# Latent projections and attention in one program, with the last chunk's projections placed among the first score maxima

### What does this kernel compute?

```python
Q = (hs @ q_w + q_b).reshape(B, S, H, HD).transpose(0, 2, 1, 3)
K = (hs @ k_w + k_b).reshape(B, S, H, KPH).transpose(0, 2, 1, 3)
V = (hs @ v_w + v_b).reshape(B, S, H, KPH).transpose(0, 2, 1, 3)
scores = jnp.einsum('bhsk,bhtk->bhst', Q[..., :KPH], K) / math.sqrt(KPH)
attn = jax.nn.softmax(scores, axis=-1)
ao = jnp.einsum('bhst,bhtv->bhsv', attn, V)
```

### Which lines change?

The function of the projections becomes a class whose pieces the attention's own engine programs call, so the barrier between them goes. The transposes, the products and the values take banks of PSUM that the attention owns. The inverse root moves from a ScalarE square root to a GpSimd power, four tiles at a time, and ScalarE instead of VectorE moves q and k out of PSUM with their biases. SyncE issues the stores of chunks 0 and 1, the loads of groups 0 and 1, and then the stores of chunks 2 and 3. On TensorE the products of chunk 3 stand behind the first three items of maxima; on VectorE the values of chunk 3 are placed before item 3, the rest of the split is taken before item 5 and the low parts before item 8 (BETWEEN). ScalarE no longer waits for the last stores before its exponentials.

```diff
@@ -530,153 +530,173 @@
             sp.dma_start(self.vb[64 * n:64 * (n + 1), :], vb.partition_broadcast(64)).then_inc(self.w_in, 16)
 
-def phase_qkv(nc, X, stats, W, ident, identb, B, qkd):
...
+class Projections:
+    def __init__(self, m, X, stats, W, B, ident, identb, room, spare, ps_s, ps_m, ps_o, qkd):
+        self.X, self.stats, self.W, self.B, self.ident, self.identb, self.qkd = X, stats, W, B, ident, identb, qkd
+        self.ps_s, self.ps_m, self.ps_o = ps_s, ps_m, ps_o
+        size = 2 * 2 * CHUNK
+        parts = PARTS * size // 2
+        self.part = room[:, 0:parts].bitcast(BF16).rearrange("p (s n a c) -> p s n a c", s=2, n=2, a=PARTS)
+        self.xn = room[:, parts:parts + size].rearrange("p (s t d) -> p s t d", s=2, t=4)
+        self.xT = room[:, parts + size:parts + 2 * size].rearrange("p (s k c) -> p s k c", s=2, k=KD)
+        self.full = spare.rearrange("p (s n) c -> p s n c", s=2)
+        self.mv = m.sb("mv", [P, TILES, 2])
+        self.root, self.rstd = m.sb("root", [P, TILES]), m.sb("rstd", [P, TILES])
+        self.minus_half, self.qb = m.sb("minus_half", [P, 4]), m.sb("qb", [P, 1])
+        self.half_set, self.qb_scaled = m.sem("half_set"), m.sem("qb_scaled")
+        self.s_aggr, self.s_var, self.s_rstd = m.sem("s_aggr"), m.sem("s_var"), m.sem("s_rstd")
+        self.normed, self.turned, self.xT_in = m.sem("normed"), m.sem("turned"), m.sem("xT_in")
+        self.qk_made, self.v_made, self.qk_full, self.v_placed = (m.sem("qk_made"), m.sem("v_made"), m.sem("qk_full"),
+                                                                  m.sem("v_placed"))
+        self.split_hi, self.rest1, self.split_mid, self.split_lo = (m.sem("split_hi"), m.sem("rest1"), m.sem("split_mid"),
+                                                                    m.sem("split_lo"))
+        self.residual = m.sem("residual")
+        self.scale = float(HD) ** -0.5
+    def bank_of(self, c, n):
+        return self.ps_m[:, c, n, :] if c < 2 else (self.ps_s[:, 2, :], self.ps_o[:, :])[n]
+    def values_bank(self, c):
+        return self.ps_o if c < 2 else self.ps_s[:, 0, :]
+    def store(self, sp, c):
+        s, b, at = c % 2, c // 2, (c % 2) * CHUNK
+        sp.wait_ge(self.split_lo, 2 * c + 2)
+        for n in range(2):
+            sp.dma_start(self.qkd[n, :, b * P:(b + 1) * P, at:at + CHUNK].rearrange("a p n -> p a n"),
+                         self.part[:, s, n, :, :]).then_inc(self.B.stored[s], 16)
+    def turn(self, pe, c):
+        pe.wait_ge(self.normed, c + 1)
+        if c:
+            pe.wait_ge(self.xT_in, c)
+        if c == 3:
+            pe.wait_ge(self.v_placed, 3)
+        for t in range(4):
+            for k in range(KD):
+                mm = pe.transpose(self.ps_s[:, k, t * P:(t + 1) * P], self.xn[:, c % 2, t, k * P:(k + 1) * P], self.ident[:, :])
+        mm.then_inc(self.turned, 1)
+    def products(self, pe, c):
+        pe.wait_ge(self.xT_in, c + 1)
+        if c == 2:
+            pe.wait_ge(self.v_placed, 2)
+        if c == 3:
+            pe.wait_ge(self.qk_full, 6)
+        for n in range(2):
+            for k in range(KD):
+                mm = pe.matmul(self.bank_of(c, n), self.W.w[:, n, k, :], self.xT[:, c % 2, k, :], start=k == 0, stop=k == KD - 1)
+        mm.then_inc(self.qk_made, 1)
+    def value_products(self, pe, c):
+        if c == 1:
+            pe.wait_ge(self.v_placed, 1)
+        for t in range(4):
+            for k in range(KD):
+                mm = pe.matmul(self.values_bank(c)[:, t * P:(t + 1) * P], self.xT[:, c % 2, k, t * P:(t + 1) * P],
+                               self.W.w[:, 2, k, :], start=k == 0, stop=k == KD - 1)
+        mm.then_inc(self.v_made, 1)
+    def aggregate(self, dve, c):
+        for t in range(4 * c, 4 * c + 4):
+            dve.bn_aggr(self.mv[:, t, :], self.stats[:, t, :]).then_inc(self.s_aggr, 1)
+    def norm(self, dve, c):
+        dve.wait_ge(self.s_aggr, 4 * c + 4)
+        dve.wait_ge(self.s_rstd, c + 1)
+        if c >= 2:
+            dve.wait_ge(self.turned, c - 1)
+            dve.wait_ge(self.residual, c - 1)
+        for t in range(4):
+            n = 4 * c + t
+            ins = dve.tensor_scalar(self.xn[:, c % 2, t, :], self.X[:, n, :], self.mv[:, n, 0:1], self.rstd[:, n:n + 1],
+                                    ALU.subtract, ALU.mult)
+        ins.then_inc(self.normed, 1)
+    def place_values(self, dve, c):
+        b = c // 2
+        dve.wait_ge(self.v_made, c + 1)
+        for t in range(4):
+            ins = dve.tensor_tensor(self.B.V[:, b * GROUP:(b + 1) * GROUP, (c % 2) * 4 + t, :],
+                                    self.values_bank(c)[:, t * P:(t + 1) * P].rearrange("p (g n) -> p g n", g=GROUP),
+                                    self.W.vb[:, :].rearrange("p (g n) -> p g n", g=GROUP), ALU.add)
+        ins.then_inc(self.v_placed, 1)
+    def rest(self, dve, c):
+        s = c % 2
+        dve.wait_ge(self.split_hi, c + 1)
+        dve.tensor_tensor(self.full[:, s, :, :], self.full[:, s, :, :], self.part[:, s, :, 0, :], ALU.subtract).then_inc(self.rest1, 1)
+    def low_parts(self, dve, c):
+        s = c % 2
+        dve.wait_ge(self.split_mid, c + 1)
+        for n in range(2):
+            dve.tensor_tensor(self.part[:, s, n, 2, :], self.full[:, s, n, :], self.part[:, s, n, 1, :],
+                              ALU.subtract).then_inc(self.split_lo, 1)
+    def inverse_roots(self, pool, c):
+        t = slice(4 * c, 4 * c + 4)
+        pool.wait_ge(self.s_aggr, 4 * c + 4)
+        pool.tensor_scalar(self.root[:, t], self.mv[:, t, 1], EPS, None, ALU.add).then_inc(self.s_var, 1)
+        pool.wait_ge(self.s_var, c + 1)
+        pool.tensor_tensor(self.rstd[:, t], self.root[:, t], self.minus_half[:, :], ALU.pow).then_inc(self.s_rstd, 1)
+    def add_rows(self, pool, c):
+        pool.wait_ge(self.normed, c + 1)
+        for t in range(4):
+            n = 4 * c + t
+            ins = pool.tensor_tensor(self.X[:, n, :], self.X[:, n, :], self.xn[:, c % 2, t, :], ALU.add)
+        ins.then_inc(self.residual, 1)
+    def take_turned(self, act, c):
+        act.wait_ge(self.turned, c + 1)
+        if c >= 2:
+            act.wait_ge(self.v_made, c - 1)
+        act.activation(self.xT[:, c % 2, :, :], self.ps_s[:, 0:2, :], ACT.Copy).then_inc(self.xT_in, 1)
+    def fill(self, act, c):
+        s = c % 2
+        act.wait_ge(self.qk_made, c + 1)
+        if c == 0:
+            act.wait_ge(self.qb_scaled, 1)
+        if c >= 2:
+            act.wait_ge(self.split_lo, 2 * (c - 1))
+        act.activation(self.full[:, s, 0, :], self.bank_of(c, 0), ACT.Identity, bias=self.qb[:, :], scale=self.scale).then_inc(self.qk_full, 1)
+        act.activation(self.full[:, s, 1, :], self.bank_of(c, 1), ACT.Identity, bias=self.W.kb[:, :]).then_inc(self.qk_full, 1)
+    def high_parts(self, act, c):
+        s = c % 2
+        act.wait_ge(self.qk_full, 2 * c + 2)
+        if c >= 2:
+            act.wait_ge(self.B.stored[s], 32 * (c // 2))
+        act.activation(self.part[:, s, :, 0, :], self.full[:, s, :, :], ACT.Copy).then_inc(self.split_hi, 1)
+    def mid_parts(self, act, c):
+        s = c % 2
+        act.wait_ge(self.rest1, c + 1)
+        act.activation(self.part[:, s, :, 1, :], self.full[:, s, :, :], ACT.Copy).then_inc(self.split_mid, 1)
 
 
@@ -687,6 +707,7 @@
 BEFORE_TURN = 4
 TURN_AFTER = 5
 SUM_LAG = 2
+BETWEEN = (3, 5, 8)
 E_SLOTS = 3
 STEPS = UNITS * GROUP + 1
 
@@ -708,7 +729,7 @@
         eng.wait_ge(sem, n)
 
 
-def phase_attention(nc, prefetch, ident, identb, B, qkd, aon, aod):
+def phase_attention(nc, X, stats, prefetch, ident, identb, W, B, room, qkd, aon, aod):
 
 
 
@@ -733,8 +754,10 @@
         item_made, item_read = m.sem("item_made"), m.sem("item_read")
         m_max, m_hi, m_mid, m_parts = m.sem("m_max"), m.sem("m_hi"), m.sem("m_mid"), m.sem("m_parts")
         step_made, step_read, summed, sums_out = m.sem("step_made"), m.sem("step_read"), m.sem("summed"), m.sem("sums_out")
+        identb_in = m.sem("identb_in")
         stored = [m.sem(f"stored{n}") for n in range(SLOTS)]
         OST = GROUP + 1
+        T = Projections(Scope(nc, ctx, "qkv"), X, stats, W, B, ident, identb, room, e[:, 0, :, :], ps_s, ps_m, ps_o, qkd)
 
         def item(i):
 
@@ -761,7 +784,14 @@
                     sp.dma_start(aon[g * GROWS + j * HD:g * GROWS + (j + 1) * HD, at],
                                  o[32 * j:32 * j + HD, s % SLOTS, :]).then_inc(stored[s % SLOTS], 16)
 
+            T.store(sp, 0)
+            T.store(sp, 1)
+            for n in range(2):
+                sp.wait_ge(B.stored[n], B.all_stored // 2)
+            B.load(sp, qkd, 0)
             B.load(sp, qkd, 1)
+            T.store(sp, 2)
+            T.store(sp, 3)
             for s in range(STAGES):
                 maxima(s)
                 if s >= 2:
@@ -769,6 +799,7 @@
                 if s == 4:
                     for n in range(2):
                         sp.wait_ge(B.stored[n], B.all_stored)
```

(73 more changed lines are left out.)

### Where does the old version spend its time?

One profiled execution on the slowest core, in us unless ns is written; L12 is line 12 of the kernel. 1 busy time (PEld: TensorE's weight loads), 2 busy tenths in 40 slices (PEclk: granted clock), 3 DMA queues, 4 the chain that ended last, 5 costly groups with the idle time before them and its releaser, 6 DMA issues. The chain is left out here.

```text
span 963.8 us, 18576 instructions
## 1 busy us (share of the span) xinstructions
PE 798.5 (83%) x6443; PEld 466.7 (48%) x6443; DVE 691.9 (72%) x1066; ACT 572.1 (59%) x1222; POOL 270.7 (28%) x371
## 2 busy tenths in 40 slices
PE   6999775589999999999976679999937688777774
PEld 6788553012222222222225569999935567534443
DVE  4588555989999999999604813253229899888894
ACT  1433222079999999999980345554413465568894
POOL 8333242000000000000000045565324445544440
PEclk9999977579999999999995789999975699986798
DMA  6000002100000100132227622222135000000000
GB/s 195 1 0 0 1 33 94 70 18 29 31 21 25 33 26 22 28 97 64 72 80 233 213 64 72 72 67 78 56 123 143 1 1 0 1 1 9 15 33 34
DMA packets 42751, 51.90 MB, mean 54 GB/s; under 512 B 8088, under 2 KB 33944, under 8 KB 42544
## 3 DMA queue, kind: packets, MB, share of 16 engines
q1 hardware_dynamic: 38928, 40.65, 14.1%
q0 software_dynamic: 3744, 10.23, 3.5%
HBM read 36.90 MB, written 13.77 MB: 53 GB/s over the span
## 5 line engine op out<-in xcount | busy, mean ns | idle before, releaser
L866 DVE TENSOR_REDUCE att_mh<-att_ps_m 128x2 f32<-128x1024 f32 x256 | 294.9, 1220 | 15.6 <-PE att_ps_m L794 15.4
L920 ACT ACTIVATE att_e<-att_ps_s 128x512 f32<-128x512 f32 x512 | 277.1, 596 | 19.4 <-PE att_ps_s L813 11.0
L829 PE MATMUL att_ps_o<-att_e,attn_v 128*32 128x256 f32 x2048 | 163.6, 393 | 6.7 <-ACT att_o L908 6.7
L794 PE MATMUL att_ps_m<-attn_k,attn_q 48*128 48x512 bf16 x512 | 104.7, 406 | 22.7 <-DVE att_mh L866 11.7
L813 PE MATMUL att_ps_s<-attn_q,attn_k 51*128 51x512 bf16 x512 | 101.4, 392 | 8.8 <-ACT att_e L920 7.8
L829 PEld LDWEIGHTS att_ps_o<-att_e,attn_v 128*32 128x32 f32 x2048 | 41.2, 108 | 111.3 <-issue 54.7
L877 POOL CAST att_mp<-att_mf 128x16 bf16<-128x16 f32 x16 | 3.1, 196 | 288.1 <-DVE att_mf L859 288.1
L813 PEld LDWEIGHTS att_ps_s<-attn_q,attn_k 51*128 51x128 bf16 x512 | 25.0, 93 | 116.2 <-ACT att_e L920 109.4
L1274 PE MATMUL moe_banks<-moe_mla 128*128 128x128 f32 x624 | 77.2, 278 | 1.5 <-ACT moe_num L1335 1.5
L1476 DVE TENSOR_TENSOR moe_num<-moe_banks,rw_b 128x256 f32<-128x256 f32 x39 | 16.6, 425 | 84.5 <-PE moe_banks L1284 81.8
L1274 PEld LDWEIGHTS moe_banks<-moe_mla 128*128 128x128 f32 x624 | 73.8, 194 | 2.2 <-issue 1.7
(11 more groups left out here) (264 smaller groups left out, 1390.7 us busy)
## 6 DMA issues: line engine op xcount, KB each, us to landing
rw_w<-w_dram SPq DMA_DIRECT2D x8, 512.0 KB, 4.1
moe_w<-w_dram SPq DMA_DIRECT2D x8, 512.0 KB
rw_w<-moe_results SPq DMA_DIRECT2D x8, 512.0 KB, 9.2
qk_parts<-qkv_part SPq DMA_DIRECT2D x8, 384.0 KB, 3.2
X<-x_dram SPq DMA_DIRECT2D x4, 512.0 KB, 8.6
moe_rows<-moe_mla SPq DMA_DIRECT2D x4, 512.0 KB, 2.9
out_dram<-X SPq DMA_DIRECT2D x8, 256.0 KB, 2.1
attn_q<-qk_parts SPq DMA_DIRECT2D x32, 48.0 KB
```

What stands on the lines that cost most here:

```text
L794: mm = pe.matmul(ps_m[:, i % 2, side, :], q[rows, s, c, t * P:(t + 1) * P], k[rows, g, c, half * 512:(half + 1) * 512], start=True, stop=True)
L829: mm = pe.matmul(ps_o[32 * j:32 * (j + 1), at], v[:, s // 2 % SLOTS, w, j, :], e[:, u % E_SLOTS, j, at], start=w == part == 0, stop=w == U ...
L866: dve.tensor_reduce(mh[:, s % 2, half, :, c, t], ps_m[:, i % 2, :, :], AX.X, ALU.max).then_inc(item_read, 1)
L920: act.activation(e[:, u % E_SLOTS, j, :], ps_s[:, n % BANKS, :], ACT.Exp).then_inc(step_read, 1)
```

### What were the times without the change?

| | |
|---|---|
| median of 3 runs | 967.43 us (965.17 to 970.07) |
| profiled execution | 965.55 us, span 963.8 us |
| busy share of the span | PE 83%, DVE 72%, ACT 59%, POOL 28% |
| maxima, L866 (DVE) | 256, 294.9 us busy, 1220 ns each |
| exponentials, L920 (ACT) | 512, 277.1 us busy, 596 ns each |
| first normalisation statistics combined (L109) | at 117.83 us |
| first load of group 0 issued (L507) | at 152.66 us |
| first maximum read (L866) | at 169.76 us |
| first exponential (L920) | at 197.31 us |
| last maximum read | at 474.1 us |

### What did the forecast say?

The prediction took VectorE's maxima to bound the kernel from the first item on. Its terms, 10 - 2.4 - 1.3 = 6.3 us slower, gave 967.4 + 6.3 = 973.7; predicted 973.5 us, range 966 to 979.

### What happened to the run time?

Slower: a run takes 0.81% more time than it did.

The changed kernel takes 975.16 us (974.33 to 975.78, median of 4) against 967.17 us (965.17 to 970.07) in the same comparison: the ratio is 1.0081, with a 95% interval of 1.0058 to 1.0105, so it is slower by 8.0 us. The profiled execution took 974.33 us, its span 972.5 us.

What follows compares the result with a forecast made beforehand.

Steps and rivals of the forecast that it cites:

- What bounds it: VectorE's maxima, from the first item on: time lost or won before the first exponential should reach the end; VectorE busy 224.01 of 230 us.
- What the last chunk (chunk 3) adds among the maxima: Chunk 3's work, now in the chain of maxima after the loads: about 10 us more before the first exponential.
- The split: Chunk 3 among the maxima: VectorE stalls about 6 us; its own pieces take 0.88, 1.23 and some 1.3 us.
- Half clock: TensorE, chunk 3's products and values after item 2: most at half speed after idling over 10 us, 8 us in all.
- The first item 2.4 us sooner: Start of the maxima: first item at about 166.7, having waited for the barrier until 169.11; 2.4 us won.
- chunks 0 and 1 were to be ready 1 us sooner: Projections ahead of the loads: shorter inverse root chain and earlier second normalisation, about 1 us won.
- The table load, 1.3 us: ScalarE before the first exponential: without a square root the exponential's table stays loaded, 1.3 us won.
- The way to the other side: Dense products lift TensorE's clock through the first exponentials: 7.5 us for 10, 4 us back, time about 967; faster 0.14.

### Why was the prediction right, and where it missed?

The main cause, shown: the last chunk's projections were moved out of an idle stretch into the chain of score maxima. Before, they ran while SyncE was still issuing the loads of the first head group. After, TensorE makes them behind the third item (an item is one tile of scores, of which VectorE takes the maxima). VectorE, which has only 1.7 us of items left to read, idles 6.2 us and then does 3.1 us of work of its own. With nothing changed but the last chunk put ahead of the first item, the kernel took 965.4 us (967.8 for the kernel before, timed beside it) against 975.2 (967.2 beside it). So the placement costs 9.8 us and accounts for all of the measured loss of 8.0 us.

**What bounds it: right.** The forecast was that a delay of the first exponential reaches the end, since VectorE is busy 224 of 230 us in the steady stretch. The first exponential came 7.5 us later, the last stage's maxima 7.2 us later, and the time rose by 8.0 us.

**What the last chunk (chunk 3) adds among the maxima: right, 10 forecast, 9.4 measured.** From the first item read to the first exponential the changed kernel takes 35.68 us, and 26.25 us with the last chunk ahead. The split came out as said: about 6 us of stall (6.3 measured, by moving TensorE's part alone ahead) and some 3.4 us of VectorE's pieces (3.1).

**Half clock: right, and not the cause in the main.** The forecast was about 8 us for products and values of the last chunk; they took 170.97 to 178.81, 7.8 us, after TensorE had idled 17 us but for the first maxima. The first four products took 3.78 us and the next four 2.48; the values took 1.95 us, as at full clock. With TensorE kept busy with useless transposes until the first item, the granted clock was 1.00, the products and values took 5.5 us, the stall fell from 6.20 to 3.64 us and the kernel took 973.2 us. So the clock is worth 2.6 us in the trace (about 2 in the time, which is hardly clear of the spread), and the order of the work the rest. The Trainium skill says in "TensorE: Matmul & The Clock Gate", in the part on the clock gate, that the clock has two states, half and full, set by how busy TensorE has been lately. By that rule the first matmuls after a long wait for loads run at half rate; the trace agrees: four 128x512 matmuls took 3.78 us at 0.50 and 1.98 us at 1.00.

**The first item 2.4 us sooner: wrong, 0.6 us measured.** This is the step that failed: the matmuls of the first item were put at 166.7 and came at 168.51, against 169.11 before. Two terms were wrong. First, chunks 0 and 1 were to be ready 1 us sooner by the GpSimd inverse root and the earlier second normalisation, and so the loads; the first load was issued 0.2 us later (152.85 against 152.66). Before, the table load of the square root ran beside the statistics and the square root itself took 0.22 us:

```profile
117.80 1.28 ACT L661 ACT_TABLE_LOAD   x1 [6.72 <-PEq L54]
...
119.24 0.22 ACT L661 ACTIVATE qkv_root<-qkv_root 128x16 f32<-128x16 f32 x1 [0.16 <-DVE qkv_root L111]
```

After, the power takes 1.04 us for 4 numbers a partition, and the first norm starts at 119.87 against 119.78:

```profile
117.84 0.64 DVE L614 BATCH_NORM_AGGREGATE qkv_mv<-stats 128x2 f32<-128x6 f32 x8 [0.97 <-PEq L54]
118.39 0.23 POOL L657 TENSOR_SCALAR qkv_root<-qkv_mv 128x4 f32<-128x4 f32 x1 [0.49 <-DVE qkv_mv L614]
118.70 1.04 POOL L659 TENSOR_TENSOR qkv_rstd<-qkv_root,qkv_minus_half 128x4 f32<-128x4 f32 x1
...
119.87 1.38 DVE L625 TENSOR_SCALAR rw_w<-X,qkv_mv,qkv_rstd 128x256 f32<-128x256 f32 x4 [1.39 <-POOL qkv_rstd L659]
```

Second, the barrier looked like 1 to 2 us of avoidable wait: the forecast leaves 2.1 us from the last issue of the group (1 us before 165.57) to 166.7. The last load of the group was issued by 165.76 and its data released the first item at 168.51, 2.75 us later, so the barrier at 169.11 had hidden a landing that came almost as late. Of the 1.8 us that were missing the loads make 1.2 and the landing 0.6. The trace before has a sign of it, which the forecast didn't use: the weight load of the same item is put down to the DMA, and the DMA engines were busy 63% of the time from 164 to 169, with the last chunks' stores, against 19% after.

```profile
169.08 0.16 PEld L794 LDWEIGHTS att_ps_m<-attn_k,attn_q 48*128 48x128 bf16 x4 [10.99 <-DMA attn_k<-qk_parts]
```

**The table load, 1.3 us: right.** It was at 196.02 before (1.28 us) and is absent after, because the square root is gone. From the first item read to the first exponential the kernel before takes 27.55 us and the changed one with the last chunk ahead of the first item 26.25, 1.3 us less. The Trainium skill says in "ScalarE: Activation LUTs", "Table sets: the hidden batching unit", that exponential and square root lie in different sets and each switch is a load. By that rule dropping the square root saves the load before the exponentials, and the trace agrees.

The sum by the measured terms is 9.4 - 0.6 - 1.3 = 7.5 us, which is the shift of the first exponential. The forecast of 973.5 was 1.7 us low: the first item makes 1.8, and two smaller misses (0.6 us too much for the last chunk, about 0.5 lost behind the first exponential) cancel. Within the last chunk two sizes were off as well: VectorE had 1.7 us of items left when the products began (170.97 to 172.65) and not 2.3, and the values ran at full clock.

**The way to the other side** was that the dense products lift the clock at once and it stays up through the first exponentials. It did rise during the products (0.50 from 174 to 175, 1.00 from 176 to 177), too late for the first five or so of the eight, and was at 0.50 from 185 to 206, through the first exponential, as it was in the same maxima even when TensorE had been busy all through the wait. In these maxima TensorE was busy about half of the time (2.86 of 5 us from 190 to 195).

**What the merge costs elsewhere.** Between the last maxima and the end the changed kernel's profiled execution loses another 1.5 us (8.7 - 7.2), and that with the last chunk ahead of the first item 1.2: its last maxima were joined at 472.01, 2.1 us before the 474.13 of the kernel before, and its span is 962.9, 0.9 us under. 0.6 us of it has a place, the barrier that ends the attention. The first matmul behind it waited 5.92 us in the kernel before, 6.53 in the changed one and in the one with the last chunk ahead, and 6.50 to 6.53 in all five merged kernels:

```profile
508.43 0.66 PE L1201 MATMUL moe_banks<-ident,rw_ow 128*128 128x128 f32 x2 [5.92 <-PEq L54]
```

```profile
516.19 0.66 PE L1294 MATMUL moe_banks<-ident,rw_ow 128*128 128x128 f32 x2 [6.53 <-PEq L54]
```

The kernels have the likely reason: line 53 clears the semaphores of a part of the program, and line 54 is a barrier of all engines. The projections' semaphores were cleared ahead of the attention before and are cleared behind it after, so by the code that barrier was moved rather than removed. No run takes that clearing out, so it isn't shown that it makes the 0.6 us. The rest lies behind it, in code that wasn't changed; there one and the same addition waited between 2.33 and 4.82 us for its DMA in the six executions (2.35 before, 2.90 in the changed kernel, 4.82 with the last chunk ahead). Whether the merge has a part in that is open.

### What carries over to other kernels?

Work that overlapped the wait for loads cost nothing here, and the same work put behind the first use of those loads was paid in full (965.4 us against 975.2), so before moving such work look at which engines idle until the loads land (here all four compute engines, from 154.8 to 168.5). "Between the items" hides work only on an engine that has slack there, and only in pieces as short as the buffers ahead: a lump of 7.8 us on TensorE against 1.7 us of items that VectorE still had to read starved VectorE for the difference, 6.2 us. And where a merge takes a barrier away, look whether the wait at the end of the merged part has grown (here from 5.92 to 6.53 us). The same merge with the last chunk kept in the wait is 0.2% faster than the kernel before (0.9979, 0.9961 to 0.9997).

### What did the runs show of the hardware that was not expected?

- A GpSimd power of 128x4 numbers took 1.04 to 1.25 us, while the addition before it took 0.23 us. For 16 values a partition in all that is four powers, 4.5 us together, against 1.5 us for the square root with its table load (1.28 + 0.22 us). Times on GpSimd are rough in these traces.
- TensorE's clock was lost in a short wait: after 13.3 us of dense transposes at 1.00 and 4.23 us idle the granted clock was 0.50 from 169 on, and the products ran at half clock, exactly as after 17 us idle (3.78 us for four matmuls both times). The transposes themselves held the clock at 1.00 as long as they ran (151 to 169 with 160 of them).
- Removing a barrier that the trace names as the releaser gained 0.6 us, not the 3.5 us from the last issue to the barrier: a DMA released the same instruction almost as late. And the wait at the barrier that ends the attention grew by 0.6 us.
